# Attention block with routed experts on one core: an early load of the output bias, earlier weight splits, the first routed rows turned before the last split, and the shared expert's first products behind the output projection

### What is the reference?

```python
def _L0_xattn_ref(dec, enc, wq, bq, wk, bk, wv, bv, wo, bo):
    q = einsum('bqe,hed->bhqd', dec, wq) + bq
    k = einsum('bke,hed->bhkd', enc, wk) + bk
    v = einsum('bke,hed->bhkd', enc, wv) + bv
    ctx = softmax(q @ k.T * HEAD_DIM ** -0.5) @ v
    return ctx.reshape(B, SQ, H * D) @ wo + bo

def _L0_ffn_ref(x, router_w, expert_bias, s1, s2, s3, w1, w2, w3):
    shared_out = silu(x @ s1) * (x @ s2) @ s3
    scores = sigmoid(x @ router_w)
    top_idx = top_k(scores + expert_bias, 2)
    gates = scores at top_idx, else 0
    routed_out = sum over e of (silu(x @ w1[e]) * (x @ w2[e]) @ w3[e]) * gates[:, e]
    return shared_out + routed_out

x = x + tanh(g_xattn) * _L0_xattn_ref(layernorm(x), ctx_1024, ...)
x = x + tanh(g_ffn) * _L0_ffn_ref(layernorm(x), ...)
```

### Which lines change?

Four things change.

- The load of `bo_sb` moves from the end of the SyncE program's step -1 to the head, behind the loads of the rows of ones, with a semaphore of its own; VectorE waits for that one alone at the head of step 0.
- In the last attention step, the splits of the shared expert's weights stand behind score events 1, 4, 7 and 10 in place of 3, 7, 11 and 15, and the split of the first input behind 12 and 13 in place of 13 and 14.
- The first of the shared expert's first three blocks (`first_up(0)`) moves from behind the last weighing of values (PV3) to behind the second half of the output projection (W1), ahead of the other two; ScalarE splits the down weights before the block's SiLU in place of after it.
- The split of the last routed expert in order (expert 7) moves behind the high and low parts of the first two tiles' turned rows, in both engines' programs.

```diff
-        rest_loaded, ones_loaded = sem("rest_loaded"), sem("ones_loaded")
+        rest_loaded, ones_loaded, bo_loaded = sem("rest_loaded"), sem("ones_loaded"), sem("bo_loaded")
...
-        N_REST = 16 * (2 * KC + 3)
+        N_REST = 16 * (2 * KC + 2)
...
+                sp.dma_start(bo_sb[:], bo.partition_broadcast(P)).then_inc(bo_loaded, 16)
 
                 def step(q):
...
-                        sp.dma_start(bo_sb[:], bo.partition_broadcast(P)).then_inc(rest_loaded, 16)
...
                             if kind == "C1" and r == NCH - 1:
-                                first_silu(0)
                                 high_down_weights(0)
                                 high_down_weights(4)
+                                first_silu(0)
...
-                        if q == NCH - 1 and kind == "ST" and u % 4 == 3 and u < 16:
-                            high_weights(2 * (u // 4))
-                        if q == NCH - 1 and kind == "ST" and u == 13:
+                        if q == NCH - 1 and kind == "ST" and u % 3 == 1 and u < 12:
+                            high_weights(2 * (u // 3))
+                        if q == NCH - 1 and kind == "ST" and u == 12:
                             act.wait_ge(xT_loaded[0], 16)
                             s.copy(xT_hi[0][:], xT[0][:]).then_inc(xT_hi_ready, 1)
...
-                        dve.wait_ge(rest_loaded, N_REST)
+                        dve.wait_ge(bo_loaded, 16)
 
                         v.tensor_scalar(bo_sb[:], bo_sb[:], tg[:, 0:1], None, ALU.mult).then_inc(bo_ready, 1)
...
-                        if q == NCH - 1 and kind == "ST" and u % 4 == 3 and u < 16:
-                            low_weights(2 * (u // 4))
-                        if q == NCH - 1 and kind == "ST" and u == 14:
+                        if q == NCH - 1 and kind == "ST" and u % 3 == 1 and u < 12:
+                            low_weights(2 * (u // 3))
+                        if q == NCH - 1 and kind == "ST" and u == 13:
...
                             if r == NCH - 1 and c == 1:
-                                first_up(1)
-                                first_up(2)
+                                for m in range(FIRST - 1):
+                                    first_up(m)
...
                         if kind == "PV3":
                             weigh_values(r, GROUPS - 1)
-                            if r == NCH - 1:
-                                first_up(0)
...
-                for e in split_order[NCH - 1:]:
+                for e in split_order[NCH - 1:-1]:
                     if e == up_words + NCH:
                         act.wait_ge(act_used, NCH * HT)
-                    if e == NCH - 1:
-                        act.wait_ge(last_stored, 32)
                     high_w12(e)
...
                 turn_in(0, 0)
                 turn_in(1, 1)
+                act.wait_ge(last_stored, 32)
+                high_w12(NCH - 1)
                 silu(0, 0)
...
-                for n in range(PRE + 1, E):
+                for n in range(PRE + 1, E - 1):
                     low_w12(n)
...
                 low_xs(0, 0)
                 low_xs(1, 1)
+                low_w12(E - 1)
                 hidden(0, 0)
```

### Where does the old version spend its time?

One profiled execution on the slowest core, in us unless ns is written; L12 is line 12 of the kernel. 1 busy time (PEld: TensorE's weight loads), 2 busy tenths in 40 slices (PEclk: granted clock), 3 DMA queues, 4 the chain that ended last, 5 costly groups with the idle time before them and its releaser, 6 DMA issues.

```text
span 891.0 us, 14606 instructions
## 1 busy us (share of the span) xinstructions
PE 797.1 (89%) x4180; PEld 612.4 (69%) x4181; DVE 499.0 (56%) x1291; ACT 353.8 (40%) x679; POOL 324.1 (36%) x343
## 2 busy tenths in 40 slices
PE   3784999999998979799999999999589999999981
PEld 2542666666665545588888888888468888888771
DVE  2572767767766544376334334335856666666651
ACT  2222666666664763433333333234622222222220
POOL 3001012012121111107777474366025555654544
PEclk9796999999999998899999999999889999999997
DMA  8963737747638310394341330313936655665576
GB/s 148 257 188 105 203 107 199 212 135 189 202 126 267 132 49 0 128 342 144 119 120 43 119 97 25 112 65 63 177 66 96 96 98 95 100 97 91 88 143 152
DMA packets 106998, 115.74 MB, mean 130 GB/s; under 512 B 35165, under 2 KB 85709, under 8 KB 106829
## 3 DMA queue, kind: packets, MB, share of 16 engines
q1 hardware_dynamic: 73624, 85.15, 33.3%
q0 software_dynamic: 16768, 18.95, 13.5%
q10 hardware_dynamic: 16565, 11.12, 4.7%
HBM read 61.67 MB, written 57.41 MB: 134 GB/s over the span
## 4 chain that ended last, share of the span: by engine, by line
PE 42%; DMA 8%; DVE 3%; issue 2%; ACT 1%; POOLq 1%; DVEq 0%; POOL 0%; ACTq 0%
PE bank L1741 12%; PE bank L1742 11%; PE bank L1743 11%; DMA sums<-ys,tile_home 7%; PE bank L1826 5%; DVE x_sb L1655 1%; PE bank L1803 1%; PE bank L1819 1%; DMA sums<-x_sb 1%; DVE act_s L1620 1%; POOLq L1434 1%; ACT act_s L1487 1%; ACT act_hi L1490 0%; DVE w_lo L1647 0%; DVE act_lo L1623 0%
## 5 line engine op out<-in xcount | busy, mean ns | idle before, releaser
L1443 POOL DMA_INDIRECT sums<-ys,tile_home x80 | 124.8, 1560 | 140.8 <-DVE ys L1696 88.4
L929 DVE TENSOR_REDUCE mx<-S 128x2 f32<-128x308 f32 x256 | 107.5, 470 | 44.9 <-PE S L1128 43.5
L746 ACT ACTIVATE probs<-S 128x512 f32<-128x512 f32 x160 | 89.7, 601 | 14.8 <-PE S L1140 7.1
L1741 PE MATMUL bank<-xT_hi,s_hi 128*128 128x512 f32 x240 | 94.2, 393 | 1.1 <-PEq L395 1.1
L1742 PE MATMUL bank<-xT_lo,s_hi 128*128 128x512 f32 x240 | 94.1, 392 | 0.0
L1743 PE MATMUL bank<-xT_hi,s_lo 128*128 128x512 f32 x240 | 93.4, 389 | 0.0
L1620 DVE TENSOR_TENSOR act_s<-act_s,bank 128x512 f32<-128x512 f32 x60 | 41.2, 687 | 90.4 <-ACT act_s L1487 90.3
L1419 POOL DMA_INDIRECT slots_x<-w,idx x64 | 66.4, 1038 | 58.0 <-DMA w<-xn_rows 35.3
L1741 PE MATMUL bank<-w_hi,xsT_hi 128*128 x160 | 71.4, 447 | 14.3 <-DVE xsT_lo L1675 14.3
L1487 ACT ACTIVATE act_s<-bank 128x512 f32<-128x512 f32 x60 | 35.8, 597 | 118.8 <-PE bank L1743 118.8
L1826 PE MATMUL bank<-w,hidT 128*128 x320 | 82.6, 381 | 0.4 <-DVE ys L1696 0.4
(11 more groups left out here) (200 smaller groups left out, 1589.2 us busy)
## 6 DMA issues: line engine op xcount, KB each, us to landing
q_st<-query_rows SPq DMA_DIRECT2D x48, 256.0 KB, 4.3
slots_x<-zeros SPq DMA_DIRECT2D x40, 256.0 KB, 4.5
xs<-slots_x ACTq DMA_DIRECT2D x78, 128.0 KB
w<-in_L_ffn_routed_w_dram SPq DMA_DIRECT2D x4, 1792.0 KB, 16.5
x_sb<-in_x_dram SPq DMA_DIRECT2D x8, 512.0 KB, 5.5
query_rows<-qh SPq DMA_DIRECT2D x16, 256.0 KB, 2.0
query_rows<-ql SPq DMA_DIRECT2D x16, 256.0 KB, 2.0
xn_rows<-xn2c SPq DMA_DIRECT2D x8, 512.0 KB, 5.4
```

Of the source, the lines that this page charges most:

```text
L746: s.activation(probs[:, g % 2, i, :], bank(q, "ST", u)[:], ACT.Exp, scale=SCALE).then_inc(probs_ready, 1)
L929: v.reduce_max(mx[:, t, :, p], bank(q, kind, u)[:, 0:2 * SK].rearrange("p (k i) -> p i k", i=2), AX).then_inc(sa_read, 1)
L1443: pool.indirect_dma_start(out=sums, out_offset=bass.IndirectOffsetOnAxis(ap=tile_home[i][:], axis=0), in_=ys[i][:], in_offset=None, comput ...
L1741: mm(out_, lhs_hi, rhs_hi, start=start, stop=False)
```

### What were the times without the change?

| | us |
|---|---|
| median of 3 runs | 895.41 |
| lowest to highest | 893.74 to 898.77 |
| the profiled execution's own time | 892.71 |
| its span in the trace | 891.0 |
| busy: TensorE matmuls (PE) | 797.1 (89%) |
| busy: VectorE (DVE) | 499.0 (56%) |
| busy: ScalarE (ACT) | 353.8 (40%) |
| busy: GpSimd (POOL) | 324.1 (36%) |

### What was predicted before the run?

TensorE was taken as the pacing engine, busy 89% of the span up to the routed tiles, so removed idle time counts. 9 + 1.5 + 3.5 - 0.5 + 0.7, about 14 us, takes 895.4 to 881 us, range 875 to 888.

### Faster or slower?

New time over old: 0.9945, so faster.

| | before | after |
|---|---|---|
| median, us | 894.36 (5 runs) | 890.37 (5 runs) |
| lowest to highest, us | 893.74 to 898.77 | 888.17 to 891.99 |
| span of the profiled execution, us | 891.0 | 890.3 |
| busy PE, us | 797.1 | 805.5 |

The ratio is 0.9945, with a 95% interval of 0.9923 to 0.9968: about 4 us faster by the medians, not the 14 us that were forecast. PE's busy time rose by 8.4 us although it does the same 4180 matmuls.

A forecast was written before the change was run, and what follows sets the result against it.

The forecast's parts named there:

- the early bias load: Head of step 0: VectorE no longer waits for the expert bias; 9 us of wait plus 1.5 us of slow matmuls gained.
- the earlier splits of the shared expert's weights: Last attention step: splits done by event 10 no longer hold VectorE ahead of the division; 3.5 us gained.
- the first shared block behind the output projection: Last turn of sums starts about 2 us earlier, but one filler less between dependent pieces; 0.5 us lost.
- the turned rows ahead of the last routed split: Hand-over: two low parts of 0.75 us come before the last split, so the first routed product starts earlier; 0.7 us gained.
- The first term: Head of step 0: VectorE's 9.31 us wait for the expert bias, with TensorE idle 9.53 us, goes; 9 us gained.
- The second: Matmuls after the clock's fall to 0.68 between 64 and 78 us mostly lose their slowness without the hole; 1.5 us, estimated.
- The fear that the emptied stretch would drop the clock: Around the last projection: clock drops for all three shared blocks; part of a slower ending at about 900 us; slower 0.02.

### Why was the prediction wrong?

**What was forecast and what came.** The forecast was 881 us, from a sum of about -14 us: the early bias load -10.5, the earlier splits of the shared expert's weights -3.5, the first shared block behind the output projection +0.5, the turned rows ahead of the last routed split -0.7. Measured were 890.37 us against 894.36, a ratio of 0.9945 (0.9923 to 0.9968). The direction was right, the size was not.

**The main cause: the earlier splits cost 4 us where 3.5 us of gain were forecast.** With the splits alone put back to their old places, the kernel took 886.16 us in place of 890.37. With the splits alone moved in the kernel before, it took 899.72 us against 895.63. So this step of the prediction had the wrong sign, and the swing of 7.6 us (from -3.5 to +4.1) is most of the 10 us that the forecast was off.

**How that step failed.** A split has two halves: ScalarE makes the high part of a weight, and VectorE subtracts it to get the low part. VectorE also makes the divisions that end each group's weighing of values and free the bank that TensorE needs for the next. The prediction looked at one hole: the fourth low part, behind score event 15, stood on VectorE just ahead of a division, waited 3.24 us for ScalarE, and TensorE lost 3.05 us. It took that hole away and did not ask which divisions the new places stand ahead of. The tables of places, counted in the step's 20 score events, answer it: on VectorE event 1 is at place 1, just ahead of the last division of the chunk before at 1.33 (-1 and VectorE's shift of 2.33), and event 10 is at 10, just ahead of the first division of this chunk at 10.22 (9.16 and a shift of 1.06). VectorE takes its program in order, and reaches each low part before ScalarE, which has the exponentials of the same event to do first, has made the high part: it waited 4.56 us at event 1 and 2.13 us at event 10, and the division started only behind it both times, at 303.94 and 321.07 us. The late divisions then left TensorE idle for 2.53 us and 4.44 us, where the old places had one hole of 3.05 us.

**A low part that also met GpSimd's add.** At event 10 the low part took 2.62 us in place of 1.22. GpSimd's add of the bias to 1024 columns of `x_sb` had started at 317.72 us and ran 2.34 us, to 320.06; the low part, started at 318.52, ended at 321.14, 1.08 us behind the add. With the splits alone moved it was the same: an add from 326.94 us, 2.35 us long, and a low part that ended 1.09 us behind it. The Trainium skill, in "SBUF — State Buffer", section "SBUF: two separate sides", describes the port pair that VectorE and GpSimd share as an exclusive lock, which the loser waits for until the holder's instruction has ended, and names VectorE operations with two SBUF inputs, against a GpSimd operation that reads SBUF, among those that need it. The traces agree: 2.62 and 2.50 us in place of 1.22. How much of the 4 us this meeting makes was not tried apart.

**Where the 4.45 us are, in TensorE's own terms.** In the trace the last attention step grew from 40.03 to 44.48 us, and TensorE's idle time in it did not (8.63 and 8.52 us): what the two holes added, shorter waits elsewhere in the step gave back. Its busy time did grow, from 31.40 to 35.96 us, as the mean granted clock went from 0.91 to 0.81: more of the step ran at the 1.2 GHz level, behind two holes in place of one. The output projection's eight matmuls behind the first hole took 3.75 us in place of 1.97, and the weighing behind the second 1.93 us in place of 1.06.

**Was it ScalarE's high parts or VectorE's low parts?** With the high parts left early and the low parts alone put back, the step took 40.35 us and both new holes were gone, so the low parts' places make the loss. But early high parts brought no gain over the old places either: idle time fell to 6.36 us and the clock to 0.87. That kernel took 889.79 us, where 882 to 886 were expected of it. Against the kernel with all of the splits put back (886.16 us) its trace is 3.0 us later at the start of this step, 2.7 of them within the first 93 us, where both run the same code: there TensorE was busy longer for the same work (in step 0, 27.41 against 25.89 us, at a clock of 0.72 against 0.82). Why the pace differed there is open.

**The early bias load: the hole went, the slow matmuls stayed.** The forecast was 10.5 us: 9 us in which VectorE, and TensorE behind it, waited for a load at the head of step 0, and 1.5 us of slow matmuls that were thought to follow from that wait. The early load alone took the kernel from 895.63 to 886.65 us, and in the trace of the whole change the stretch from the first to the last turn of score maxima went from 241.50 to 231.48 us, all of it within step 0. The first term was right: TensorE's idle time in that step fell by 9.71 us, and nothing refilled it. The second was not: its busy time fell from 26.40 to 26.02 us, and was between 25.89 and 27.41 us in the four traces with the early load, against 26.40 and 26.33 us in the two without. In the trace of the whole change the matmuls there ran at the slow pace up to about 79 us without the hole too: the granted clock between 64 and 78 us was 0.65, where it had been 0.68 with the hole. That the sum of 10.5 us came near is in part luck.

**The first shared block behind the projection was right: a small loss.** From the last weighing of values to the turn of the normalised rows it takes 20.38 us in place of 19.96, a loss of 0.42 us for a forecast of 0.5. As forecast, the last turn of sums comes 1.9 us earlier behind that weighing (2.80 us in place of 4.71), and the block then stands ahead of the turn of the normalised rows, which still waits 2.74 us for ScalarE. The three traces with the new place have 20.38 or 20.39 us, two with the old one 19.96 and 19.97; the third has 21.68, with the projection's matmuls at the slow pace. The fear that the emptied stretch would drop the clock did not come true: it was granted at 1.00 in both traces.

**The hand-over had the wrong sign.** Forecast were 0.7 us gained by taking the low parts of the first two tiles' rows, 0.75 us, off the end of the chain that the first routed product waits for. From the store of the last base rows to the first routed product it took 12.42 to 12.63 us in the three traces with the new order, and 11.58 to 11.62 us in the three with the old one. Two things are seen. The first product starts 1.05 us behind the end of the last split with the new order and 1.01 us with the old, so the gap stays whether or not the low parts stand in it, and they had cost nothing; in the trace of after TensorE's wait is put down to its own issue. And the last split's high part, which waits for the store of the rows that it overwrites, starts 9.07 us behind the start of the store's issue in place of 8.30, as that issue took 6.62 us in place of 5.37. The first loads of the next tiles are now issued within that store; that they are what slows it is likely but was not tried apart.

**The head was not the change.** The first turn of maxima came 2.85 us later in the trace of after, 1.8 us of it because the first query projection took 3.78 us in place of 1.98. It also took 3.78 us with the splits alone moved, a kernel without the early load whose first turn came at 62.34 us. The kernel before was traced in an execution of 892.71 us, faster than all of its timed runs (median 894.36), so its trace probably flatters it there.

**The sum.** By the medians the early load alone gives -9.0 us, the splits alone +4.1, together -4.9; the whole change measured -4.0. The other two parts add nothing that can be told from zero: the whole change without the splits took 886.16 us, the early load alone 886.65, with runs from 881.37 to 888.71.

### What carries over to other kernels?

When work is moved within an engine's program, list what stands next behind each new place and what the moved work itself waits for; a hole removed at one place says nothing of the others. Put the half that waits for another engine behind the instruction that a busy engine needs, not ahead of it: here that took both new holes away, though the step became no shorter than it had been. Slow matmuls are a cost of their own, and need not come and go with the length of the holes: taking away a wait of 9.5 us left them as they were, and two holes that added no idle time to their step cost 4.6 us of busy time.

### What did the runs show of the hardware that was not expected?

- The granted clock stands at 1.00 in the records of the first 26 us, while matmuls there run at half pace, those of the first query projection up to about 23 us in the trace of after. In the window view of after (columns as above) three matmuls fill a microsecond that is recorded at full clock:

```profile
21.00:22.00 1.00, 1.00 (x3) 0.35 (x2) 0.00 (x0) 0.00 (x0) 0.00 (x0) 1.00 0.89 307
```

  The four transposes at 14.57 us take 1.11 us, where four take 0.60 us later on. The durations, not the recorded clock, tell the pace there. The Trainium skill, in "TensorE: Matmul & The Clock Gate", section "Seeing it yourself", warns that these records have been unreliable; this trace agrees.
- When TensorE reaches its full pace at the start differs between traces, also between two kernels whose heads are the same: the first query projection took 1.98 us in one trace and 3.78 us in five, at a start between 18.75 and 19.26 us in all six. Two traces that are compared must be compared behind that point as well as from the start.
- The pace can differ behind equal waits too. Behind waits of 0.90 and 0.77 us the eight matmuls of the last chunk's output projection took 1.97 us in five traces, and 3.50 us in that of the early load alone:

```profile
340.61 3.50 PE L1081 MATMUL M<-wo_sb,ctxnT 128*128 128x256 f32 x8 [0.77 <-ACT ctxnT L687]
```

  One trace of a short stretch is not enough to price its slow matmuls.
